# Norms and gains folded into one product of 272 columns in the middle of an align-and-route kernel

## The edit

The gains of both norms, the subtraction of the mean (a product with a matrix of -1/256) and, for the gate, the attention product itself are multiplied into one weight matrix of 256 + 8 + 8 columns. This is done on the chip, during the forward recurrence: ScalarE scales the weights before groups 8, 11, 13 and 15 of its list, and TensorE multiplies them before groups 10, 12 and 14. The aligned rows are turned once, without a norm, and one product of 272 columns gives the attention part and the two gate parts; the scales by row are applied to the results by VectorE. The scale of the second norm is worked out from the moments of the first, as the square root of (1 + eps) * variance + eps squared. The gate's result is put together from three terms with the scales by row, and the best two are sought pair by pair. The products on TensorE are placed among the expansions, 8 products that only kept TensorE running are gone, and 5 others stand earlier. GpSimd adds the row that comes from the first bias and, as before, the sum of x and h.

```diff
+FW = H + 2 * NE
...
-        hs = spare[:, NB * H:2 * NB * H].rearrange("p (b h) -> p b h", b=NB)
+        flat = xT[:, :, :, :].rearrange("p c b j -> p (c b j)")
+        gained = flat[:, 0:HC * H].rearrange("p (c o) -> p c o", c=HC)
+        by_output = flat[:, 512:512 + HC * H].rearrange("p (c h) -> p c h", c=HC)
+        bias_wide = flat[:, 1024:1024 + 2 * HC * J].rearrange("p (n c j) -> p n c j", n=2, c=HC)
+        gained_gate = flat[:, 1424:1424 + HC * NE].rearrange("p (c e) -> p c e", c=HC)
+        through = flat[:, 1440:1440 + HC * NE].rearrange("p (c e) -> p c e", c=HC)
+        gained_through = flat[:, 1456:1456 + HC * NE].rearrange("p (c e) -> p c e", c=HC)
...
+            def add_shift(g):
+                pool.wait_ge(s_y, g + 1)
+                pool.wait_ge(s_fold, 4)
+                pool.tensor_tensor(xn[0:J, 2 * g:2 * g + 2, :], xn[0:J, 2 * g:2 * g + 2, :],
+                                   shift_row[0:J, :].unsqueeze(1).to_broadcast([J, 2, H]), ALU.add).then_inc(s_yc, 1)
+            def add_h(g):
                 pool.wait_ge(s_h, g + 1)
                 pool.tensor_tensor(xs[0:J, 2 * g:2 * g + 2, :], xs[0:J, 2 * g:2 * g + 2, :],
-                                   hs[0:J, 2 * g:2 * g + 2, :], ALU.add).then_inc(s_sum, 1)
+                                   xn[0:J, 2 * g:2 * g + 2, :], ALU.add).then_inc(s_sum, 1)
+            add_shift(0)
+            add_shift(1)
+            add_shift(2)
+            add_h(0)
+            add_shift(3)
+            add_h(1)
+            add_h(2)
+            add_h(3)
...
+            def prepare_gains():
+                act.wait_ge(s_small, 48)
+                for c in range(HC):
+                    nc.scalar.activation(gained[:, c, :], attn_w[:, c, :], ACT.Identity, scale=ln_w[:, 0, c:c + 1])
+                    nc.scalar.activation(gained_gate[:, c, :], gate_w[:, c, :], ACT.Identity, scale=ln_w[:, 2, c:c + 1])
+                    for n in range(2):
+                        last = nc.scalar.activation(bias_wide[:, n, c, :], unit[:, 0:J], ACT.Identity,
+                                                    scale=ln_w[:, 2 * n + 1, c:c + 1])
+                last.then_inc(s_fold, 1)
+            def copy_centred():
+                act.wait_ge(s_folded, 1)
+                nc.scalar.activation(folded[:, :, 0:H], bank[4][:, :].rearrange("p (c o) -> p c o", c=HC), ACT.Copy)
+                nc.scalar.activation(folded[:, :, H:H + NE], bank[5][:, 0:HC * NE].rearrange("p (c e) -> p c e", c=HC), ACT.Copy)
+                nc.scalar.activation(by_output[:, :, :], bank[2][:, :].rearrange("p (c h) -> p c h", c=HC), ACT.Copy)
+                nc.scalar.activation(shift_row[0:J, :], bank[6][0:J, 0:H], ACT.Copy)
+                nc.scalar.activation(gate_row[0:J, 1, :], bank[5][0:J, 16:16 + NE], ACT.Copy).then_inc(s_fold, 1)
+            def copy_through():
+                act.wait_ge(s_folded, 2)
+                at = bank[5][:, 32:32 + HC * NE].rearrange("p (c e) -> p c e", c=HC)
+                nc.scalar.activation(through[:, :, :], at, ACT.Copy)
+                for c in range(HC):
+                    last = nc.scalar.activation(gained_through[:, c, :], at[:, c, :], ACT.Identity, scale=ln_w[:, 0, c:c + 1])
+                last.then_inc(s_fold, 1)
+            def copy_gates():
+                act.wait_ge(s_folded, 3)
+                nc.scalar.activation(folded[:, :, H + NE:FW], bank[5][:, 48:48 + HC * NE].rearrange("p (c e) -> p c e", c=HC),
+                                     ACT.Copy)
+                nc.scalar.activation(gate_row[0:J, 0, :], bank[5][0:J, 24:24 + NE], ACT.Copy).then_inc(s_fold, 1)
             act.wait_ge(s_pool, POOL_ALL)
             for g in range(W // GC):
+                if g == 8:
+                    prepare_gains()
+                if g == 11:
+                    copy_centred()
+                if g == 13:
+                    copy_through()
+                if g == 15:
+                    copy_gates()
...
-            def deviation(n, g):
-                act.wait_ge(s_mv[n], g + 1)
-                nc.scalar.activation(std[0:J, n, 2 * g:2 * g + 2], mv[0:J, n, 2 * g:2 * g + 2, 1],
-                                     ACT.Sqrt, bias=eps[0:J, :]).then_inc(s_dev[n], 1)
-            def norm(n, g, src, ready):
-                act.wait_ge(s_scale[n], g + 1)
+            def deviation(g):
+                act.wait_ge(s_mv, g + 1)
+                nc.scalar.activation(std[0:J, 0, 2 * g:2 * g + 2], mv[0:J, 0, 2 * g:2 * g + 2, 1],
+                                     ACT.Sqrt, bias=eps[0:J, 0:1])
+                nc.scalar.activation(std[0:J, 1, 2 * g:2 * g + 2], mv[0:J, 0, 2 * g:2 * g + 2, 1],
+                                     ACT.Sqrt, bias=eps[0:J, 1:2], scale=1.0 + EPS).then_inc(s_dev, 1)
+            def copy_turned(g):
+                act.wait_ge(s_xt, g + 1)
+                nc.scalar.activation(xT[:, :, 2 * g:2 * g + 2, :],
+                                     bank[g % 2][:, 0:HC * 2 * J].rearrange("p (c b j) -> p c b j", c=HC, b=2),
+                                     ACT.Copy).then_inc(s_xtc, 1)
+            def second_norm(g):
+                act.wait_ge(s_scale, g + 1)
                 for b in (2 * g, 2 * g + 1):
-                    last = nc.scalar.activation(zs[0:J, b, :], src[0:J, b, :], ACT.Identity,
-                                                scale=rstd[0:J, n, b:b + 1], bias=shift[0:J, n, b:b + 1])
-                last.then_inc(ready, 1)
-            def copy_turned(g, first_bank, gain, turned, copied):
-                act.wait_ge(turned, g + 1)
-                for c in range(HC):
-                    last = nc.scalar.activation(xT[:, c, 2 * g:2 * g + 2, :],
-                                                bank[first_bank + g % 2][:, 2 * c * J:2 * (c + 1) * J].rearrange(
-                                                    "p (b j) -> p b j", b=2),
-                                                ACT.Identity, scale=ln_w[:, gain, c:c + 1],
-                                                bias=ln_w[:, gain + 1, c:c + 1])
-                last.then_inc(copied, 1)
-            act.wait_ge(s_small, 48)
-            for turn in range(1, PG + 4):
-                g1, g2, g3 = turn - 1, turn - 2, turn - 4
-                if g1 < PG:
-                    deviation(0, g1)
-                if 0 <= g2 < PG:
-                    deviation(1, g2)
-                if 0 <= g3 < PG:
-                    deviation(2, g3)
-                if 0 <= g2 < PG:
-                    if g2 == 0:
-                        act.wait_ge(s_exp, PG)
-                    norm(1, g2, xn, s_z)
-                if 0 <= g3 < PG:
-                    act.wait_ge(s_zt, g3 + 1)
-                    norm(2, g3, hs, s_t)
-                if 0 <= g2 < PG:
-                    copy_turned(g2, 0, 0, s_zt, s_ztc)
-                if 0 <= g3 < PG:
-                    act.wait_ge(s_att, g3 + 1)
-                    copy_turned(g3, 2, 2, s_tt, s_ttc)
+                    last = nc.scalar.activation(xn[0:J, b, :], xs[0:J, b, :], ACT.Identity,
+                                                scale=rstd[0:J, 0, b:b + 1], bias=shift[0:J, 0, b:b + 1])
+                last.then_inc(s_y, 1)
+            def h_deviation(g):
+                act.wait_ge(s_hv, g + 1)
+                nc.scalar.activation(std[0:J, 2, 2 * g:2 * g + 2], mv[0:J, 2, 2 * g:2 * g + 2, 1],
+                                     ACT.Sqrt, bias=eps[0:J, 0:1]).then_inc(s_hdev, 1)
+            def third_norm(g):
+                act.wait_ge(s_hscale, g + 1)
+                for b in (2 * g, 2 * g + 1):
+                    last = nc.scalar.activation(zs[0:J, b, :], xn[0:J, b, :], ACT.Identity,
+                                                scale=rstd[0:J, 2, b:b + 1], bias=shift[0:J, 2, b:b + 1])
+                last.then_inc(s_t, 1)
+            deviation(0)
+            copy_turned(0)
+            deviation(1)
+            second_norm(0)
+            second_norm(1)
+            deviation(2)
+            copy_turned(1)
+            second_norm(2)
+            h_deviation(0)
+            deviation(3)
+            copy_turned(2)
+            copy_turned(3)
+            second_norm(3)
+            h_deviation(1)
+            act.wait_ge(s_exp, PG)
+            third_norm(0)
+            third_norm(1)
+            h_deviation(2)
+            third_norm(2)
+            h_deviation(3)
+            third_norm(3)
...
-            for turn in range(PG + 4):
-                g0, g1, g2, g3, g4 = (turn - n for n in LAG)
-                if g0 < PG:
-                    dve.wait_ge(s_exp, g0 + 1)
-                    nc.vector.tensor_tensor(two(xs, g0), two(xs, g0), pair(4 + g0), ALU.add).then_inc(s_x2, 1)
-                for n, g in ((0, g1), (1, g2), (2, g4)):
-                    if 0 <= g < PG:
-                        dve.wait_ge(s_dev[n], g + 1)
-                        last = nc.vector.reciprocal(rstd[0:J, n, 2 * g:2 * g + 2], std[0:J, n, 2 * g:2 * g + 2])
-                if turn:
```

(277 more changed lines are left out.)

1 line of the change is left out of this document (removed).

## The computation

```python
def _align_one(small, large):            # small: 361 context rows, large: 100 normed rows
    D = _pairwise_euclidean(small, large)
    R = _dtw_cost(D)                     # R[i,j] = D[i,j] + min(up, left, diagonal)
    i_idx, j_idx, valid = _backtrack(R, T_small, T_large)
    contrib = small[i_idx] * valid[:, None]
    return jnp.zeros((T_large, d)).at[j_idx].add(contrib)

x = x + align(ctx_1024, _layernorm(x))
# then, with xn = _layernorm(x):
h = xn + einsum('bsh,oh->bso', _layer_norm(xn, ln1_g, ln1_b), attn_w)
t = _layer_norm(h, ln2_g, ln2_b)
logits = einsum('th,eh->te', t, gate_w)              # 8 experts, the best two are used
out = sum over the two of comb * (silu(t @ gate_proj.T) * (t @ up_proj.T)) @ down_proj.T
x = x + h + out
```

## Baseline

| what | value |
|---|---|
| time, median of 3 runs | 365.64 us (364.8 to 366.91) |
| the profiled execution: its time, its span | 365.95 us, 364.2 us |
| busy PE / PEld | 276.7 / 245.7 us (76% / 67% of the span) |
| busy DVE | 171.0 us (47%) |
| busy ACT | 100.5 us (28%) |
| busy POOL | 55.5 us (15%) |
| chain that ended last, by engine | issue 36%, DVE 26%, PE 17%, POOL 7%, DMA 7%, ACT 5% |

### Its profile

One profiled execution on the slowest core, in us unless ns is written; L12 is line 12 of the kernel. 1 busy time (PEld: TensorE's weight loads), 2 busy tenths in 40 slices (PEclk: granted clock), 3 DMA queues, 4 the chain that ended last, 5 costly groups with the idle time before them and its releaser, 6 DMA issues.

```text
span 364.2 us, 6452 instructions
## 1 busy us (share of the span) xinstructions
PE 276.7 (76%) x1866; PEld 245.7 (67%) x1867; DVE 171.0 (47%) x848; ACT 100.5 (28%) x379; POOL 55.5 (15%) x74
## 2 busy tenths in 40 slices
PE   5977376640006797762799999999999999999991
PEld 2756365530005575551599999999999999999980
DVE  3565588899999686627721211221211222212220
ACT  3356032226878514850021011011011011011100
POOL 3600000000000001210312112222112222111111
PEclk9789589995555999965799999999999999999997
DMA  7713789950000000014196878978886666786211
GB/s 204 212 34 86 108 219 335 419 225 0 2 0 1 3 0 0 3 36 144 29 288 220 245 232 293 299 223 305 292 253 195 184 203 219 246 257 183 76 14 16
DMA packets 35215, 57.39 MB, mean 158 GB/s; under 512 B 9477, under 2 KB 16485, under 8 KB 33809
## 3 DMA queue, kind: packets, MB, share of 16 engines
q10 hardware_dynamic: 19818, 32.33, 26.3%
q1 hardware_dynamic: 12304, 20.62, 17.5%
q0 software_dynamic: 3072, 4.20, 7.3%
HBM read 52.23 MB, written 4.91 MB: 157 GB/s over the span
## 4 chain that ended last, share of the span: by engine, by line
issue 36%; DVE 26%; PE 17%; POOL 7%; DMA 7%; ACT 5%; DVEq 0%; POOLq 0%; ACTq 0%; SPq 0%
POOL out L496 5%; DVE cost L826 5%; DVE reach L884 5%; DMA out<-big,target 4%; PE bank L1333 3%; PE bank L1233 3%; PE bank L1154 3%; DVE cost L821 2%; DVE below L866 2%; DVE reach L863 2%; PE bank L1194 2%; DVE shared L822 2%; POOL cost L478 2%; ACT xT L631 1%; ACT ctxn L623 1%
## 5 line engine op out<-in xcount | busy, mean ns | idle before, releaser
L1333 PE MATMUL bank<-big,weights 128*128 128x128 f32 x1024 | 119.7, 275 | 1.0 <-DVE big L1068 1.0
L1333 PEld LDWEIGHTS bank<-big,weights 128*128 128x128 f32 x1024 | 118.0, 192 | 2.2 <-DVE big L1068 1.2
L1077 DVE TENSOR_TENSOR big<-cost,bank 128x512 f32<-128x512 f32 x32 | 22.0, 687 | 111.1 <-PE bank L1333 75.0
L1345 PE MATMUL bank<-weights,big 128*128 x256 | 61.2, 382 | 0.3 <-issue 0.2
L669 ACT ACTIVATE cost<-bank 128x512 f32<-128x512 f32 x32 | 19.1, 597 | 147.4 <-PE bank L1333 147.4
L1345 PEld LDWEIGHTS bank<-weights,big 128*128 128x128 f32 x256 | 46.1, 190 | 5.9 <-issue 0.9
L1194 PE MATMUL bank<-attn_w,ident 128*128 128x256 f32 x58 | 16.7, 451 | 33.7 <-DVE reach L884 33.7
L1194 PEld LDWEIGHTS bank<-attn_w,ident 128*128 128x128 f32 x58 | 13.2, 233 | 36.2 <-issue 33.9
L478 POOL DMA_INDIRECT cost<-normed_rows,fetch x16 | 16.4, 1022 | 121.7 <-PE bank L1320 103.4
L496 POOL DMA_INDIRECT out<-big,target x16 | 25.3, 1584 | 36.6 <-DVE big L1084 32.9
L471 POOL TENSOR_TENSOR xs<-xs,ctxn 100x512 f32<-100x512 f32 x4 | 5.1, 1272 | 138.9 <-DVE ctxn L957 138.9
(11 more groups left out here) (220 smaller groups left out, 351.8 us busy)
## 6 DMA issues: line engine op xcount, KB each, us to landing
weights<-gate_proj ACTq DMA_DIRECT2D x30, 512.0 KB, 5.8
weights<-up_proj ACTq DMA_DIRECT2D x30, 512.0 KB, 7.1
weights<-down_proj SPq DMA_DIRECT2D x8, 1024.0 KB, 15.8
ctxn<-ctx_n SPq DMA_DIRECT2D x2, 1024.0 KB, 6.3
shared<-ctx_t SPq DMA_DIRECT2D x4, 300.0 KB, 5.7
shared<-ctx_t SPq DMA_DIRECT2D x2, 600.0 KB, 8.9
weights<-gate_proj SPq DMA_DIRECT2D x2, 512.0 KB, 12.0
weights<-up_proj SPq DMA_DIRECT2D x2, 512.0 KB, 12.7
```

The source lines that it names most:

```text
L1077: nc.vector.tensor_tensor(hidT[:, q, :, :], act_g[:, q, :].rearrange("p (f j) -> p f j", f=4), bank[2 + q][:, :].rearrange("p (f j) -> p f ...
L1333: last = nc.tensor.matmul(bank[2 * k + q][:, f * ST:(f + 1) * ST], gate_up_w[:, p, k, c, o:o + 128], tT[:, p, c, :], start=(c == 0), stop= ...
L1345: last = nc.tensor.matmul(bank[6][:, 0:H], hidT[:, q, f, :], down_w[:, bass.ds(at + o, H)], start=(q == 0 and f == 0), stop=(q == 1 and f ...
```

## Forecast, written ahead of the run

It took a chain hopping between TensorE, VectorE and ScalarE as the bound, then VectorE: 139.1 plus 17.3 us ends at 156.4, about 10 us earlier, less 1 us for backlog. It predicted 356.5 us, range 352.5 to 360.5.

## Timing with the edit

Change in run time: -2.9%.

The changed kernel took 355.34 us (median of 4 runs, 354.24 to 358.0) against 366.27 us for the kernel before in the same comparison (364.8 to 367.49): a ratio of 0.9714, 95% interval 0.9645 to 0.9782, so between 2.2% and 3.6% faster. The profiled execution took 354.76 us with a span of 353.0 us, against 364.2 us before.

A forecast was written before the change was run, and what follows sets the result against it.

The forecast's parts named there:

- The waits go, and VectorE then sets the end: Middle part: a chain hopping between TensorE, VectorE and ScalarE bounds before; VectorE bounds after, ending at 156.4, about 10 us earlier.
- The end of the last expansion: TensorE, fourth expansion with turns and products placed among the expansions: 125.36 + 10.62 + 2 x 0.5 + 2.1 = 139.1 us.
- 48 expanding products: TensorE before the change: the last of the 48 expanding products ends at 135.98 us.
- The sum of VectorE's steps behind it: VectorE after the fourth expansion: residual 1.8, hidden states 7.2, gate steps 6.4, scale 0.4, ScalarE trips 1.5; 17.3 us.
- The gate steps: VectorE, behind the fourth expansion: four gate steps of an estimated 1.6 us each, 6.4 us.
- Hidden states: VectorE, behind the fourth expansion: three of 0.7 + 0.75 + 0.25 and some 0.7 us of small operations, 7.2 us.
- each trip to ScalarE: Behind the fourth expansion: three trips to ScalarE for the deviation, 1.5 us together.
- The stretch up to the end of the search: The end of the search for the two best gates moves from 166.67 to 156.4 us, about 10 us earlier.
- The price of folding in the forward recurrence: TensorE, forward recurrence: some 7 us of folding products added, about 7 us free; 1 us taken off for a backlog.
- The way to a slower kernel: Forward recurrence: ScalarE and TensorE wait on one another's folding steps; some 12 us backlog delays backward pass, 367.6 us; slower 0.04.
- Whatever the middle part saves arrives at the end: After the search, ranking, slots and experts follow in one line, so the middle part's saving should arrive at the end.

## Review

### Why the prediction held, and where its steps were off

The main cause of the measured 10.9 us (366.27 to 355.34) is that the way from the expansions to the two best experts, with three norms, two turns and two products in a row, became one turn, one product and a handful of steps on VectorE. From the first expansion to the end of the search for the best two, the kernel took 41.31 us before and 28.93 us after, 12.4 less. With only the attention folded, its products standing among the expansions, and the gate still turned and multiplied by itself, this stretch took 30.83 us, 10.5 less than before. Folding the gate as well gave the other 1.9, of which about 1.0 is a lower TensorE clock in the last turn and gate products (an estimate).

Order alone doesn't explain the gain. The folded kernel with every turn and product behind the last expansion still took only 33.04 us; the order adds 4.1 to the 8.3 that are left without it. The kernel before, with its second norm in a buffer of its own and without the idle products ahead of its first turn, took 38.28 us, a gain of 3.0; its first turn had its rows only 0.14 us after the last expansion had ended.

TensorE's clock is a part of the price of the old way. In the kernel before, the products of the last pairs ran mostly at the lower of two levels (granted clock 0.50 to 0.59), and took some 2.7 us longer than the same products at 1.00, an estimate; the attention products of one pair, for example, took 3.23 us in place of 1.97. In the changed kernel all products of this part ran at 1.00. So the fold's gain of 12.4 us is not all hops and waits. Whether it is the shorter way that spared it the low clock was not tried.

Step by step:

- **The waits go, and VectorE then sets the end.** The prediction said that the middle part was bound by hops between three engines, and that VectorE's own work would bound it after the change. Behind the last expansion VectorE was busy 54% of the time before (16.42 of 30.69 us) and 87% after (13.79 of 15.87 us); over the whole stretch from the first expansion its work hardly changed (25.87 and 24.35 us). With the moments of the hidden state taken twice on VectorE the part was 1.95 us longer, 0.65 for each of three pairs. So it holds for three pairs of the four; in the second pair a small step of VectorE waits for an addition on GpSimd (0.73 us in place of 0.16), and the doubled operation cost nothing there.
- **The end of the last expansion** was put at 139.1 us and came at 138.48. The 48 expanding products of which the prediction speaks are 24 products, with two records each in the trace; the sum doesn't hang on it.
- **The sum of VectorE's steps behind it** was put at 17.3 us and measured 15.87. The gate steps were the term that was too large: 1.6 us were taken for each, and three of them took 1.20, 1.24 and 1.23 us once their square root had come. The second took 1.98, 0.76 of it the wait for GpSimd. Hidden states took 2.2 us where 2.4 were taken, and each trip to ScalarE 0.46 where 0.5 were. The stretch up to the end of the search was to be 10.3 us shorter and was 12.4 us shorter.
- **The price of folding in the forward recurrence** was put at 1 us, for some 7 us of products. The products took some 8.1 us; TensorE fell 5.5 us behind and needed the recurrence's remaining groups to catch up, and the backward pass began 0.60 us later after the last forward step than before. The way to a slower kernel that the prediction named, a backlog of 12 us, did not come: the one wait of TensorE for ScalarE's copies that the trace shows in the folding took 1.09 us. The price is not steady, though. In four traces with the same folding the price was 0.60, 0.64 and 0.65 us at a granted clock of 1.00, and 1.94 us in the one where the clock was 0.50 for 2.3 us in the midst of it. Whether the folding brings that fall on is open.
- **Whatever the middle part saves arrives at the end**: this step missed by 0.96 us. From the end of the search to the first expert product, the kernel took 15.27 us before and 16.23 after. Half of it, 0.47, is ScalarE's switch to the sigmoid's table, which the prediction had not looked at. Before, ScalarE was done with its norms early and loaded the table while it waited. Now its last norm ends after the search, and the load stands on the way:

```profile
153.43 1.09 ACT L715 ACTIVATE ctxn<-xn,shift,rstd 100x256 f32<-100x256 f32 x2 [0.53 <-DVE shift L1060]
154.53 1.28 ACT L741 ACT_TABLE_LOAD   x1
155.83 0.21 ACT L741 ACTIVATE tops<-tops 100x16 f32<-100x16 f32 x1
```

```profile
156.07 0.17 DVE L1102 CAST w_part<-tops 100x16 bf16<-100x16 f32 x1 [0.92 <-ACT tops L741]
```

  From the end of the search to VectorE's reading of the counts it is 2.44 us after the change, 1.97 before, and 1.97 again in the kernel with only the attention folded, where the load fell into ScalarE's wait. The 1.28 us of the load are what the Trainium skill gives in "ScalarE: Activation LUTs", section "What ACT_TABLE_LOAD costs" (about 1283 ns). It adds a drain of some 1.38 us to every switch; here the sigmoid starts 1.31 us after the norm ahead of the load has ended, so no such drain is seen, and the measurement decides.

- The other half, 0.49, is the five products that only keep TensorE running ahead of the experts (ten records in the trace): 4.31 us in place of 3.82. In that stretch the granted clock had a mean of 0.55 after and 0.62 before, that is, mostly the lower level (0.5, 1.2 GHz), after TensorE had done only short products since the middle part. It needn't be the folding's doing: in the kernel before with its second norm in a buffer of its own, the same five products took 4.62 us at a granted clock of 0.50. What decides how early the clock rises there was not tried.

That the predicted 356.5 us lies within 1.2 us of the measured time is partly luck, since misses cancel: the middle part gained 2.1 us more than was summed up (12.4 against 10.3), the 0.96 us behind the search were not foreseen, and the 0.80 us by which the changed kernel's trace is ahead at the last forward step were there before the folding began.

### What to carry to other kernels

Where a stage hops between engines and none of them sets its end (here TensorE was busy 69% of the time, ScalarE 60% and VectorE 54%), follow the way of the pieces of work through the engines, not the busy time: with VectorE's work nearly unchanged, folding norms and scales into the weights, and placing the products where the fold allows it, took 12.4 of 41.3 us off the stretch. Expect a fold to be worth less than the hops it removes if it moves steps to the engine that becomes the bound: folding the gate took 5.6 us off the last pair's way (9.54 to 3.97) and gained 1.9. Compare products at the same granted clock before crediting the fold with all of a difference. After such a change, look at what the faster stage now catches up with, here a table load that used to be hidden, and, on an engine that runs its list in order, at which entry a late piece holds up work that doesn't need it.

### What the runs showed of the hardware that was not expected

A step of VectorE with 2 elements a row ended with an addition on GpSimd where the two met: 145.62 against 145.59 us in the changed kernel (0.73 us in place of 0.16), 145.85 against 145.84 with the moments taken twice, and 140.21 against 140.20 with the products behind the expansions (0.60 us). The step reads both of its inputs from SBUF. The Trainium skill says in "SBUF — State Buffer", section "Who interferes with whom", that a VectorE instruction with two SBUF inputs contends with a GpSimd instruction that reads SBUF, and calls the pair of ports that the two share "an exclusive lock"; these three endings agree with it. An operation with one input kept its length: in the changed kernel the moments of a pair took 0.74 us from 142.88 us on, beside an addition that began at 143.11, and 0.75 us from 129.00 us on, ahead of GpSimd's first addition.
